# Moving two stores between the queues of SyncE and ScalarE, regrouping the context loads, and moving one small pair of GpSimd's instructions at the end of an attention and feed-forward kernel

## The chip, the cores and the metric

The kernel runs on one core of a Trainium2 chip. The metric is the device time of one execution in microseconds (us), lower is better. The engines are TensorE (PE), VectorE (DVE), ScalarE (ACT), GpSimd (POOL) and SyncE (SP), which only issues transfers. ACT issues transfers too, from its own instruction stream.

## What is computed

```python
def reference(x, ctx_1024, mask, weights, bias, weight_q, weight_scale, ffn_bias):
    q = layernorm(x)                                    # x: 8 x 512 x 512
    scores = einsum('bqd,bkd->bqk', q, ctx_1024) / 0.72
    attn = softmax(scores, axis=-1) * mask
    o = einsum('bqk,bkd->bqd', attn, ctx_1024) + bias
    x = x + einsum('bqd,de->bqe', o, weights)
    y = layernorm(x)                                    # then an int8-like product
    x_scale = max(amax(abs(y), -1), 1e-6) / 127.0
    y_q = clip(round(y / x_scale), -128, 127)
    return x + (y_q @ weight_q.T) * x_scale * weight_scale + ffn_bias
```

All is float32 but `weight_q`, which is int8. Each large product in float32 is made of three products of rounded parts: high by high, high by low, low by high.

## The kernel before

The 4096 rows are 32 tiles of 128 rows, four to a batch. The work is a pipeline over tiles that is written out by hand: every engine runs a function `step(base, d)` for tile `base + d`, and within one step it handles several tiles at different stages. Tiles 0 to 3 are the head, 4 to 27 the loop (24 steps, unrolled), 28 to 31 with some steps behind them the tail. Within a stream the order is the order of the code; between streams semaphores are waited for.

In step d of the loop:

- PE: scores of tile d (12 matmuls), `attend(d-2)` (12), `feed_forward(d-4)` (4), the product of context tile d+4 with the weights (12). 40 matmuls in all.
- DVE: turns the next context tile (`turn_ctx`, L1145), computes the quantisation's scalars (`gains`), takes the maximum of the scores (L1242), turns x blocks (L1145), multiplies by the mask (`masked`, L1254, writes `probs`), adds the residual (L1219), turns the probabilities (`turn_probs`, L1229, from the buffer `p_blocks`, which the trace shows as `wq_rows`), and splits and scales.
- ACT: rounds the context (L881), `round_integers` (L961) and `store_integers` (L973, writes `x_int`) for tile d-3, exponentials (L984), splits, sums, the normalised tile (L891), and its store `store_rows` (L912).
- POOL: the low parts (L1539, L1547), additions (L1566, L1592), inverse square roots (L1578), and `add_up(d-4)` (L1532), which writes the finished tile `out_tile`.

Two arrays go through DRAM to be turned. The normalised rows are written to `norm_rows` by ACT and read back in blocks by SP (`load_rows`, L499, 4 transfers). The probabilities are written to `prob_rows` (`store_probs`, L1020, on ACT) and read back by SP (`load_probs`, L540, 4 transfers, which wait for `prob_rows_stored`, that is for the store to have landed).

SP's step d in the loop, in order: `turn_integers(d-4)` (L548, a transposing transfer that waits for `x_int`), `load_rows(d+1)`, `load_x(d+4)` (L470), `load_mask(d+2)` (L503), `load_probs(d-1)`, half of the context load for a pair of tiles (`load_half_pair`, L490, 2 transfers of 128 KB in each step, the first half of a pair two steps ahead of its use), and `store_out(d-5)` (L554). SP is at its step d+1 while the others are in the second half of step d.

At the end, in the step after tile 31, POOL runs `inverse_deviation(31)` (L1575 and L1578), `add_ffn_bias(30)` (L1592), `add_up(28)` (L1532) and `add_ffn_bias(31)` (L1592). The inverse deviation of tile 31 goes into `gains(31)` on DVE (L1275 to L1283), and that into the rounding of the last tile (`round_last`, L1318 and L1324).

Of the kernel before, what the change touches and what calls it, by code (L numbers as in the profile page):

```python
# [37 lines left out]
P = 128  # L38
# [3 lines left out]
BLOCK = 32  # L42
QUADS = P // BLOCK
# [4 lines left out]
PER_BATCH = ROWS // P  # L48
# [15 lines left out]
TAIL = LOOP_FIRST + LOOPS * BODY  # L64
# [28 lines left out]
LAST = TILES - 1  # L93
# [3 lines left out]
def exists(base, n):  # L97

    return 0 <= base + n < TILES


def last_batch(base):

    return isinstance(base, int) and base == TAIL


def in_loop(base):

    return LOOP_FIRST <= base < TAIL
# [7 lines left out]
def slot(n, ring):  # L117

    return (PHASE + n) % ring


def wait_count(eng, sem, base, n):

    if isinstance(base, int):
        if base + n > 0:
            eng.wait_ge(sem, base + n)
    else:
        assert LOOP_FIRST + n > 0
        eng.wait_ge(sem, base + n)
# [58 lines left out]
def xattn_ffn_kernel(nc, x, ctx_rows, mask, weights, attn_bias, weight_q, weight_scale, ffn_bias, out):  # L188
    x_rows = x.rearrange("b s d -> (b s) d")
    ctx_flat = ctx_rows.rearrange("b s d -> (b s) d")  # L190
# [6 lines left out]
    with ExitStack() as stack:  # L197
# [52 lines left out]
        ctx_in = sb("ctx_in", [P, 4, D])  # L250
# [186 lines left out]
        def is_tile(base, n, tile):  # L437

            return isinstance(base, int) and base + n == tile
# [28 lines left out]
        def _(sp):  # L468
# [10 lines left out]
                    sp.dma_start(blocks.rearrange("i t (a c) -> i (t a) c", a=QUADS),  # L479
                                 rows[:, :, b * P:(b + 1) * P]).then_inc(loaded[k // 2], 16)  # L480

            def load_half_pair(base, n, h):


                wait_count(sp, ct_raw_ready, base, n - 4 + 2 - PER_BATCH)
                k = slot(n, 4)
                rows = ctx_flat[bass.ds((base + n) * P, 2 * P), :].rearrange("(a i) d -> i a d", i=BLOCK)
                for b in range(h * QUADS // 2, (h + 1) * QUADS // 2):
                    blocks = ctx_in[b * BLOCK:(b + 1) * BLOCK, k:k + 2, :]
                    sp.dma_start(blocks.rearrange("i t (a c) -> i (t a) c", a=QUADS),  # L490
                                 rows[:, :, b * P:(b + 1) * P]).then_inc(ctx_loaded[k // 2], 16)

            def load_rows(base, n, row):

                quads = norm_rows[bass.ds(row, P), :].rearrange("(a i) d -> i a d", i=BLOCK)
                wait_rows(sp, norm_rows_stored, base, n)
                for b in range(QUADS):
                    blocks = x_blocks[b * BLOCK:(b + 1) * BLOCK, slot(n, 4), :]
                    sp.dma_start(blocks.rearrange("i (a c) -> i a c", a=QUADS),  # L499
                                 quads[:, :, b * P:(b + 1) * P]).then_inc(x_blocks_loaded[slot(n, 2)], 16)  # L500
# [27 lines left out]
            def load_ffn_constants():  # L528
# [2 lines left out]
                sp.dma_start(wscale_wide[:, :], weight_scale.rearrange("(a d) -> a d", a=1).to_broadcast([P, D])) \  # L531
                    .then_inc(wscale_loaded, 16)

            def load_probs(base, n, row):

                quads = prob_rows[bass.ds(row, P), :].rearrange("(a i) d -> i a d", i=BLOCK)
                wait_bounced(sp, prob_rows_stored, base, n)
                for b in range(QUADS):
                    blocks = p_blocks[b * BLOCK:(b + 1) * BLOCK, slot(n, 2), :]
                    sp.dma_start(blocks.rearrange("i (a c) -> i a c", a=QUADS),  # L540
                                 quads[:, :, b * P:(b + 1) * P]).then_inc(p_blocks_loaded[slot(n, 2)], 16)
# [8 lines left out]
            def store_out(base, n, row):  # L550

                wait_count(sp, out_ready, base, n + 1)
                k = slot(n, 2)
                sp.dma_start(out_rows[bass.ds(row, P), :], out_tile[:, k, :]).then_inc(out_stored[k], 16)  # L554

            def step(base, d, row):

                bounced = in_loop(base)
                n = d - 4
                if exists(base, n) and (in_loop(base) or base + n < BY_PE):  # L560
                    turn_integers(base, n)
                n = d + 1
                if is_tile(base, n, BY_PE_ROWS):

                    sp.wait_ge(w_lo_ready, NT)
                    sp.wait_ge(bias_terms_ready, NT)
                if exists(base, n) and not is_tile(base, n, 1) and (not last_batch(base) or d == 0):
                    load_rows(base, n, row + n * P)
                n = d + 4
                if exists(base, n):  # L570

                    wait_count(sp, x1_ready, base, n - 8 + 1)
                    load_x(row + n * P, slot(n, 8))
                n = d + 2
                if exists(base, n):

                    wait_count(sp, probs_ready, base, n - 4 + 1)
                    load_mask(row + n * P, slot(n, 4))
                if is_tile(base, d, 1):
                    load_ffn_constants()  # L580
                    sp.wait_ge(wq_rows_ready, 1)
                    for o in range(NT):
                        sp.dma_start_transpose(wq_t[:, :, o * P:(o + 1) * P], wq_rows[:, o, :]) \
                            .then_inc(wq_turned, 16)
                if is_tile(base, d, PER_BATCH - 1):

                    sp.wait_ge(wq_turned, 16 * NT)
                if bounced:
                    load_probs(base, d - 1, row + (d - 1) * P)

                n = d + 6 - d % 2
                if exists(base, n) and base + n >= 2 * PER_BATCH:
                    load_half_pair(base, n, d % 2)
                n = d - 5
                if in_loop(base) and exists(base, n):
                    store_out(base, n, row + n * P)
                elif is_tile(base, n + 1, LAST):
                    store_out(base, n, row + n * P)
                    for h in range(2):

                        sp.wait_ge(last_out_ready, h + 1)
                        sp.dma_start(out_rows[LAST * P:TILES * P, half_of(h)], last_out[:, half_of(h)]) \
                            .then_inc(last_stored, 16)
                elif last_batch(base):
                    store_out(base, n, row + n * P)
                if last_batch(base) and d < 2:
                    load_rows(base, d + 2, row + (d + 2) * P)
# [269 lines left out]
        def _(act):  # L877
# [31 lines left out]
            def store_rows(base, n, row):  # L909

                wait_count(act, x_norm_ready, base, n + 1)
                act.dma_start(norm_rows[bass.ds(row, P), :], x_norm[:, slot(n, 2), :]).then_inc(norm_rows_stored[slot(n, 2)], 16)  # L912
# [29 lines left out]
            def step(base, d):  # L942
# [71 lines left out]
                    nc.scalar.activation(x1_neg[:, slot(n, 2), :], x1_of(base, n), ACT.Identity,  # L1014
                                         bias=meanvar2[:, slot(n, 4), 0:1], scale=-1.0).then_inc(x1_neg_ready, 1)

                def store_probs(n):

                    wait_count(act, probs_ready, base, n + 1)
                    act.dma_start(prob_rows[bass.ds((base + n) * P, P), :], probs[:, slot(n, 2), :]) \  # L1020
                        .then_inc(prob_rows_stored[slot(n, 2)], 16)

                def add_up_x1_squares(n):

                    wait_count(act, x1_neg_ready, base, n + 1)
# [3 lines left out]
                if is_middle(base, d):  # L1029
                    split_next_ctx(d + 4)  # L1030
                    if in_loop(base):
                        round_integers(d - 3)
                        store_integers(d - 3)
                    exponentials()
                    split_next_x()
                    add_up_x(base, d + 4)
                    if base + d < TAIL - 1:
                        store_probs(d)
                    if in_loop(base):
                        split_late_vw(d + 3)  # L1040
                        centre(d - 2)
                        split_bounced_probs(d - 1)
                        add_up_x1_squares(d - 2)
                    add_up_squares(base, d + 4)
                    normalise(base, d + 3)
                    store_rows(base, d + 3, (base + d + 3) * P)
                    return
                if is_tile(base, d, TAIL):
                    split_next_x()
# [424 lines left out]
        def _(pool):  # L1474
# [51 lines left out]
            def step(base, d):  # L1526
# [109 lines left out]
                if last_batch(base) and exists(base, d - 1):  # L1636
                    if is_tile(base, d - 1, TAIL):
                        inverse_deviation(d - 2)
                    if not is_tile(base, d - 1, LAST):
                        inverse_deviation(d - 1)  # L1640
                    if is_tile(base, d - 1, TAIL):
                        add_up(d - 4)
                        add_ffn_bias(d - 2)
                    else:
                        if is_tile(base, d - 1, LAST):
                            inverse_deviation(d - 1)
                        add_ffn_bias(d - 2)
                        add_up(d - 4)
                    if is_tile(base, d - 1, LAST):
                        add_ffn_bias(d - 1)  # L1650
                if is_tile(base, d - 2, LAST):
# [33 lines left out]
```

## Time and profile before

| | us |
|---|---|
| median of 3 runs | 320.97 (320.02 to 321.78) |
| the profiled execution | 320.97 |
| its span | 319.2 |
| PE busy | 309.6 (97%) |
| DVE, ACT, POOL busy | 262.5, 245.2, 259.2 |
| mean granted TensorE clock, share of full speed | 0.994 |

The span is what the profile covers; 1.8 us of the execution's own time lie around it. An engine's busy time is counted from its instructions; SP has none in this sense, so its load is read from the times of its transfers' issues and from its waits. "Landing" is the time from the start of an issue to the last of the transfer's completion marks.

### The profile page before, as it was taken

The numbers are of one execution on the slowest core, as the hardware profiler recorded it, in microseconds if no ns is written. First come the engines' busy times: TensorE is split into PE (matmuls) and PEld (weight loads), VectorE is DVE, ScalarE is ACT, GpSimd is POOL, SyncE is SP. The second block draws the span as 40 slices with busy tenths as digits, with TensorE's granted clock in tenths as the row PEclk, the third lists the DMA queues.
The fourth block names the chain that finished last, engine by engine and source line by source line (L and its number), as shares of the span: only waits on it lengthen the run. The fifth ranks groups of instructions, "written<-read, shape, count | busy, mean of one in ns | idle before, by whom it ended". The sixth has DMA issues, their size and how long they took to land.

```text
span 319.2 us, 5339 instructions
## 1 busy us (share of the span) xinstructions
PE 309.6 (97%) x1418; PEld 241.8 (76%) x1418; DVE 262.5 (82%) x565; ACT 245.2 (77%) x494; POOL 259.2 (81%) x362
## 2 busy tenths in 40 slices
PE   8999999999999999999999999999999999999964
PEld 7888867777777787777777777777777877776652
DVE  2988765889888888898888888988888888779794
ACT  5467877888988888889888888888888888766340
POOL 3274687898999988889899898899998889668593
PEclk9999999999999999999999999999999999999997
DMA  7996867899989899998998989878987984431112
GB/s 210 286 230 197 202 190 224 240 267 199 285 249 255 239 268 244 227 251 238 234 273 242 262 222 264 253 208 243 274 244 217 273 229 137 115 115 50 51 66 99
DMA packets 88173, 68.39 MB, mean 214 GB/s; under 512 B 25040, under 2 KB 67792, under 8 KB 88144
## 3 DMA queue, kind: packets, MB, share of 16 engines
q1 hardware_dynamic: 80368, 53.90, 64.5%
q10 hardware_dynamic: 7776, 14.16, 13.4%
q8 instruction: 11, 0.18, 0.2%
q14 instruction: 18, 0.15, 0.2%
HBM read 41.16 MB, written 22.54 MB: 200 GB/s over the span
## 4 chain that ended last, share of the span: by engine, by line
PE 80%; POOL 9%; issue 4%; DVE 3%; DMA 2%; ACT 1%; SPq 0%; DVEq 0%; POOLq 0%
PE ps_scores L639 7%; PE ps_scores L641 7%; PE ps_attn L641 7%; PE ps_scores L640 7%; PE ps_attn L640 7%; PE ps_attn L639 7%; PE ps_ffn L813 7%; PE ps_vw L641 4%; PE ps_vw L639 4%; PE ps_vw L640 4%; PE ps_ut L641 4%; PE ps_ut L639 4%; PE ps_ut L640 4%; POOL x_in L1566 2%; POOL xt_lo L1547 2%
## 5 line engine op out<-in xcount | busy, mean ns | idle before, releaser
L639 PE MATMUL ps_scores<-ct_hi,xt_hi 128*128 128x512 f32 x124 | 48.7, 393 | 0.6 <-POOL xt_lo L1547 0.5
L641 PE MATMUL ps_scores<-ct_hi,xt_lo 128*128 128x512 f32 x124 | 48.3, 389 | 0.0
L640 PE MATMUL ps_scores<-ct_lo,xt_hi 128*128 128x512 f32 x124 | 48.3, 389 | 0.0
L639 PE MATMUL ps_attn<-vw_hi,pt_hi 128*128 128x512 f32 x120 | 47.1, 392 | 0.0
L641 PE MATMUL ps_attn<-vw_hi,pt_lo 128*128 128x512 f32 x120 | 46.7, 389 | 0.0
L640 PE MATMUL ps_attn<-vw_lo,pt_hi 128*128 128x512 f32 x120 | 46.7, 389 | 0.0
L1566 POOL TENSOR_TENSOR x_in<-x_in,bias_w 128x512 f32<-128x512 f32 x32 | 41.6, 1299 | 0.7 <-issue 0.7
L1547 POOL TENSOR_TENSOR xt_lo<-xt_raw,xt_hi 128x512 fp32r<-128x512 f32 x29 | 37.3, 1286 | 4.3 <-ACT xt_hi L916 4.3
L1242 DVE TENSOR_REDUCE neg_max<-ps_scores 128x1 f32<-128x512 f32 x32 | 22.1, 690 | 22.0 <-PE ps_scores L641 21.9
L1532 POOL TENSOR_TENSOR out_tile<-ffn_out,x_plus 128x512 f32<-128x512 f32 x28 | 39.6, 1415 | 0.0
L1592 POOL TENSOR_TENSOR x_plus<-x,ffn_bias_wide 128x512 f32<-128x512 f32 x28 | 36.2, 1294 | 3.7
L1539 POOL TENSOR_TENSOR ct_lo<-ct_raw,ct_hi 128x512 fp32r<-128x512 f32 x28 | 36.8, 1314 | 2.8 <-ACT ct_hi L881 2.8
L881 ACT ACTIVATE ct_hi<-ct_raw 128x512 fp32r<-128x512 f32 x28 | 17.7, 633 | 21.1 <-DVE ct_raw L1145 20.6
L1145 DVE STREAM_TRANSPOSE xt_raw<-x_blocks 128x512 f32<-128x512 f32 x30 | 32.7, 1091 | 0.0
L813 PE MATMUL ps_ffn<-wq_t,xq_t 128*128 128x512 bf16 x120 | 31.1, 382 | 0.8 <-ACT xq_t L955 0.7
L1145 DVE STREAM_TRANSPOSE ct_raw<-ctx_in 128x512 f32<-128x512 f32 x28 | 30.8, 1101 | 0.0
L891 ACT ACTIVATE x_norm<-x_in,norm 128x512 f32<-128x512 f32 x32 | 25.8, 805 | 4.9 <-POOL norm L1514 4.9
L1014 ACT ACTIVATE x_neg<-x,meanvar 128x512 f32<-128x512 f32 x31 | 22.4, 722 | 9.0 <-DVE meanvar L1223 6.4
L1219 DVE SCALAR_TENSOR_TENSOR x<-ps_attn,inv_sum,x_in 128x512 f32<-128x512 f32 x27 | 20.2, 749 | 9.8 <-PE ps_attn L641 9.8
L639 PEld LDWEIGHTS ps_scores<-ct_hi,xt_hi 128*128 128x128 f32 x124 | 23.3, 188 | 6.5 <-POOL xt_lo L1547 1.7
L961 ACT ACTIVATE x_round<-x_neg,round_magic,neg_gain 128x512 f32<-128x512 f32 x31 | 25.3, 815 | 3.6 <-DVE neg_gain L1283 3.6
L639 PE MATMUL ps_vw<-w_hi,ct_hi 128*128 128x512 f32 x64 | 27.6, 431 | 0.0
(187 smaller groups left out, 828.0 us busy)
## 6 DMA issues: line engine op xcount, KB each, us to landing
x_in<-in_x_dram SPq DMA_DIRECT2D x32, 256.0 KB, 3.5
mask_in<-in_mask_BxSxS_fk_dram SPq DMA_DIRECT2D x32, 256.0 KB, 4.0
out_dram<-out_tile SPq DMA_DIRECT2D x31, 256.0 KB, 3.9
norm_rows<-x_norm ACTq DMA_DIRECT2D x30, 256.0 KB, 3.6
x_blocks<-norm_rows SPq DMA_DIRECT2D x120, 64.0 KB, 2.7
ctx_in<-in_ctx_dram SPq DMA_DIRECT2D x56, 128.0 KB, 3.8
prob_rows<-probs ACTq DMA_DIRECT2D x24, 256.0 KB, 2.7
wq_rows<-prob_rows SPq DMA_DIRECT2D x96, 64.0 KB, 3.3
```

The costliest lines, as they stand in the source:

```text
L639: nc.tensor.matmul(bank_, lhs_hi(t), rhs_hi(t), start=(t == 0), stop=False)
L640: nc.tensor.matmul(bank_, lhs_hi(t), rhs_lo(t), start=False, stop=False)
L641: last = nc.tensor.matmul(bank_, lhs_lo(t), rhs_hi(t), start=False, stop=(t == NT - 1))
L813: last = nc.tensor.matmul(ffn_bank(base, n)[:, :], xq_t[:, slot(n, 2), t, :], wq_t[:, t, :], start=(t == 0), stop=(t == NT - 1))
L891: nc.scalar.activation(x_norm[:, slot(n, 2), :], x_in[:, slot(n, 8), :], ACT.Identity, bias=norm1[:, k, 1:2], scale=norm1[:, k, 0:1]).then ...
L961: nc.scalar.activation(x1_round[:, slot(n, 2), :], x1_neg[:, slot(n, 2), :], ACT.Identity, bias=round_magic[:, 0:1], scale=col(neg_gain, n ...
L1145: nc.vector.transpose(into.rearrange("p t (a i) -> p t a i", a=QUADS), blocks.rearrange("p (a j t) -> p t a j", a=QUADS, t=NT)).then_inc(r ...
L1532: nc.gpsimd.tensor_tensor(out_tile[:, slot(n, 2), :], ffn_out[:, slot(n, 2), :], x1_plus_of(base, n), ALU.add).then_inc(out_ready, 1)
L1539: nc.gpsimd.tensor_tensor(ct_lo[:, batch_of(n), :, j * P:(j + 1) * P], ct_raw[:, slot(n, 2), :, :], ct_hi[:, batch_of(n), :, j * P:(j + 1) ...
L1547: nc.gpsimd.tensor_tensor(flat(xt_lo[:, slot(n, 2), :, :]), flat(xt_raw[:, slot(n, 2), :, :]), flat(xt_hi[:, slot(n, 2), :, :].bitcast(F32 ...
L1566: nc.gpsimd.tensor_tensor(x_in[:, slot(d, 8), :], x_in[:, slot(d, 8), :], bias_w[:, :], ALU.add).then_inc(x_plus_ready, 1)
L1592: nc.gpsimd.tensor_tensor(into, x1_of(base, n), ffn_bias_wide[:, :], ALU.add).then_inc(x1_plus_ready, 1)
```

## The change

1. `store_probs` goes from ACT's stream to SP's, where it stands for tile d-1 behind `load_rows` and ahead of `load_x`, `load_mask` and `load_probs` of the same tile.
2. `store_out` in the loop goes from the end of SP's step to the end of ACT's, for tile d-4, behind `store_rows`. It waits for POOL's `out_ready`.
3. The context of a pair of tiles is loaded by four transfers at the start of SP's step d (d + 4 even), for tiles d+4 and d+5, where it was two transfers near the end of every step.
4. At the end, POOL's `inverse_deviation(31)` goes behind `add_ffn_bias(30)` and `add_up(28)`.

```diff
@@ SP @@
+            def store_probs(base, n, row):
+                wait_count(sp, probs_ready, base, n + 1)
+                sp.dma_start(prob_rows[bass.ds(row, P), :], probs[:, slot(n, 2), :]) \
+                    .then_inc(prob_rows_stored[slot(n, 2)], 16)
...
             def step(base, d, row):
                 bounced = in_loop(base)
+                n = d + 4
+                if n % 2 == 0 and exists(base, n) and not is_tile(base, n, PER_BATCH) \
+                        and not is_tile(base, n, PER_BATCH + 2):
+                    wait_count(sp, ct_raw_ready, base, n - 4 + 2 - PER_BATCH)
+                    load_blocks(ctx_in, ctx_flat, row + n * P, n, 2, ctx_loaded)
...
                     load_rows(base, n, row + n * P)
+                if bounced:
+                    store_probs(base, d - 1, row + (d - 1) * P)
...
                 if bounced:
                     load_probs(base, d - 1, row + (d - 1) * P)
-                n = d + 6 - d % 2
-                if exists(base, n) and base + n >= 2 * PER_BATCH:
-                    load_half_pair(base, n, d % 2)
                 n = d - 5
-                if in_loop(base) and exists(base, n):
-                    store_out(base, n, row + n * P)
-                elif is_tile(base, n + 1, LAST):
+                if is_tile(base, n + 1, LAST):
...
-                elif last_batch(base):
+                elif last_batch(base) and d > 0:
                     store_out(base, n, row + n * P)
@@ ACT @@
-                    if base + d < TAIL - 1:
-                        store_probs(d)
...
                     store_rows(base, d + 3, (base + d + 3) * P)
+                    if in_loop(base):
+                        n = d - 4
+                        wait_count(act, out_ready, base, n + 1)
+                        act.dma_start(out_rows[bass.ds((base + n) * P, P), :], out_tile[:, slot(n, 2), :]) \
+                            .then_inc(out_stored[slot(n, 2)], 16)
@@ POOL @@
                     else:
-                        if is_tile(base, d - 1, LAST):
-                            inverse_deviation(d - 1)
                         add_ffn_bias(d - 2)
                         add_up(d - 4)
+                    if is_tile(base, d - 1, LAST):
+                        inverse_deviation(d - 1)
```

On SP, two steps of the loop before (in the trace the buffer that the probabilities are read into carries the name `wq_rows`; an odd and an even step read alike):

```order
106 L548 DMA_TRANSPOSE xq_t<-x_int 128x4x128 [waits x1_int_ready]
107 L499 DMA x_blocks<-norm_rows 32x4x128 [waits norm_rows_stored0]
108 L499 DMA x_blocks<-norm_rows 32x4x128 x3
109 L470 DMA x_in<-in_x_dram 128x512 [waits x1_ready]
110 L503 DMA mask_in<-in_mask_BxSxS_fk_dram 128x512 [waits probs_ready]
111 L540 DMA wq_rows<-prob_rows 32x4x128 [waits prob_rows_stored0]
112 L540 DMA wq_rows<-prob_rows 32x4x128 x3
113 L490 DMA ctx_in<-in_ctx_dram 32x8x128 [waits ct_raw_ready]
114 L490 DMA ctx_in<-in_ctx_dram 32x8x128
115 L554 DMA out_dram<-out_tile 128x512 [waits out_ready]
```

The same engine now, the end of an odd step and an even one:

```order
46 L526 DMA prob_rows<-probs 128x512 [waits probs_ready]
47 L470 DMA x_in<-in_x_dram 128x512 [waits x1_ready]
48 L492 DMA mask_in<-in_mask_BxSxS_fk_dram 128x512 [waits probs_ready]
49 L535 DMA wq_rows<-prob_rows 32x4x128 [waits prob_rows_stored0]
50 L535 DMA wq_rows<-prob_rows 32x4x128 x3
51 L479 DMA ctx_in<-in_ctx_dram 32x8x128 [waits ct_raw_ready]
52 L479 DMA ctx_in<-in_ctx_dram 32x8x128 x3
53 L543 DMA_TRANSPOSE xq_t<-x_int 128x4x128 [waits x1_int_ready]
54 L488 DMA x_blocks<-norm_rows 32x4x128 [waits norm_rows_stored1]
55 L488 DMA x_blocks<-norm_rows 32x4x128 x3
56 L526 DMA prob_rows<-probs 128x512 [waits probs_ready]
```

The store of the probabilities now stands three places ahead of the load that waits for it, a full pair of context tiles stands ahead of the transpose in each second step, and no output store is left.

On ACT, around the border of two steps of the loop now (before, the row of `out_dram` is not there, and a row `DMA prob_rows<-probs` follows the row of `ps_xt,x_sum`):

```order
100 L909 DMA norm_rows<-x_norm 128x512 [waits x_norm_ready]
101 L1039 DMA out_dram<-out_tile 128x512 [waits out_ready]
102 L878 ACTIVATE ct_hi<-ct_raw 128x4x128 [waits ct_raw_ready]
103 L958 ACTIVATE x_round<-x_neg,round_magic,neg_gain 128x512 [waits neg_gain_ready]
104 L970 ACTIVATE x_int<-x_round 128x512 [waits x1_round_ready]
105 L981 ACTIVATE ps_scores,prob_sum<-ps_scores,neg_max 128x512 [waits neg_max_ready]
```

The output's store, with its wait for POOL, now stands ahead of the context's rounding and of the integers.

On POOL, the end of the program before:

```order
357 L1532 TENSOR_TENSOR out_tile<-ffn_out,x_plus 128x512 [waits out_stored1,x1_plus_ready,ffn_out_ready]
358 L1575 TENSOR_TENSOR var_eps<-meanvar,eps 128x1 [waits meanvar2_ready]
359 L1578 TENSOR_TENSOR rstd<-var_eps,minus_half 128x1 [waits var_eps2_ready]
360 L1592 TENSOR_TENSOR ctx_in<-x,ffn_bias_wide 128x512 [waits x1_ready]
361 L1532 TENSOR_TENSOR out_tile<-ffn_out,ctx_in 128x512 [waits out_stored0,x1_plus_ready,ffn_out_ready]
362 L1592 TENSOR_TENSOR ct_raw<-ctx_in,ffn_bias_wide 128x512 [waits last_x1_ready]
```

And now:

```order
357 L1526 TENSOR_TENSOR out_tile<-ffn_out,x_plus 128x512 [waits out_stored1,x1_plus_ready,ffn_out_ready]
358 L1586 TENSOR_TENSOR ctx_in<-x,ffn_bias_wide 128x512 [waits x1_ready]
359 L1526 TENSOR_TENSOR out_tile<-ffn_out,ctx_in 128x512 [waits out_stored0,x1_plus_ready,ffn_out_ready]
360 L1569 TENSOR_TENSOR var_eps<-meanvar,eps 128x1 [waits meanvar2_ready]
361 L1572 TENSOR_TENSOR rstd<-var_eps,minus_half 128x1 [waits var_eps2_ready]
362 L1586 TENSOR_TENSOR ct_raw<-ctx_in,ffn_bias_wide 128x512 [waits last_x1_ready]
```

Two additions of a whole tile moved ahead of the last tile's inverse deviation.

## Rows read from the trace of the kernel before

**Rows 1.** The page's parts 1 and 4: engines' busy time; the last chain's shares.

```profile
PE 309.6 (97%) x1418; PEld 241.8 (76%) x1418; DVE 262.5 (82%) x565; ACT 245.2 (77%) x494; POOL 259.2 (81%) x362
...
PE 80%; POOL 9%; issue 4%; DVE 3%; DMA 2%; ACT 1%; SPq 0%; DVEq 0%; POOLq 0%
```

**Rows 2.** Busy time by stretch: head, loop, tail, one step (last: clock, DMA share, GB/s).

```profile
0.00:50.60 50.60, 48.49 (x238) 40.28 (x238) 37.45 (x68) 32.79 (x63) 28.36 (x58) 1.00 0.83 216
50.60:268.60 218.00, 217.92 (x960) 169.75 (x961) 186.32 (x406) 187.11 (x385) 197.31 (x269) 1.00 0.89 243
268.60:319.20 50.60, 43.18 (x222) 31.74 (x220) 38.74 (x92) 25.26 (x47) 33.56 (x38) 0.96 0.29 89
146.00:155.08 9.08, 9.08 (x42) 7.07 (x41) 7.82 (x18) 7.78 (x17) 8.27 (x13) 1.00 0.89 247
```

**Rows 3.** SP's timeline, one step: start us, duration us, engine, line, transfer, count.

```profile
145.33 1.21 SPq L548 DMA_TRANSPOSE xq_t<-x_int  x1
146.59 2.04 SPq L499 DMA_DIRECT2D x_blocks<-norm_rows  x4
148.68 0.51 SPq L470 DMA_DIRECT2D x_in<-in_x_dram  x1
149.23 0.43 SPq L503 DMA_DIRECT2D mask_in<-in_mask_BxSxS_fk_dram  x1
149.70 1.86 SPq L540 DMA_DIRECT2D wq_rows<-prob_rows  x4
151.61 0.92 SPq L490 DMA_DIRECT2D ctx_in<-in_ctx_dram  x2
152.58 0.56 SPq L554 DMA_DIRECT2D out_dram<-out_tile  x1
154.39 1.20 SPq L548 DMA_TRANSPOSE xq_t<-x_int  x1
```

**Rows 4.** SP's waits from 55 to 266 us: total, times, longest.

```profile
SPq L546 <- ACT x_int L973: 19.1, 20, 1.6
SPq L540 <- DMA prob_rows<-probs: 3.0, 3, 1.3
SPq L490 <- DVE ct_raw L1145: 1.0, 3, 0.4
SPq L499 <- DMA norm_rows<-x_norm: 1.0, 2, 0.8
SPq L554 <- POOL out_tile L1532: 0.9, 1, 0.9
```

**Rows 5.** Transfers issued from 55 to 266 us: count, KB each, median landing.

```profile
prob_rows<-probs ACTq DMA_DIRECT2D x23, 256.0 KB, 2.8
x_in<-in_x_dram SPq DMA_DIRECT2D x23, 256.0 KB, 3.4
...
wq_rows<-prob_rows SPq DMA_DIRECT2D x92, 64.0 KB, 3.3
```

**Rows 6.** The same view from 279 to 292 us, where few transfers run.

```profile
out_dram<-out_tile SPq DMA_DIRECT2D x2, 256.0 KB, 2.0
```

**Rows 7.** Timeline of POOL, ACT and DVE around the border of two steps.

```profile
150.97 1.43 POOL L1532 TENSOR_TENSOR out_tile<-ffn_out,x_plus 128x512 f32<-128x512 f32 x1
...
151.55 0.35 ACTq L912 DMA_DIRECT2D norm_rows<-x_norm  x1
...
152.29 0.63 ACT L881 ACTIVATE ct_hi<-ct_raw 128x512 fp32r<-128x512 f32 x1 [0.77 <-DVE ct_raw L1145]
...
155.24 0.65 DVE L1254 TENSOR_TENSOR probs<-ps_scores,mask_in 128x512 f32<-128x512 f32 x1
```

**Rows 8.** POOL's timeline near the end.

```profile
306.29 0.19 POOL L1575 TENSOR_TENSOR var_eps<-meanvar,eps 128x1 f32<-128x1 f32 x1 [0.26 <-DVE meanvar L1310]
306.56 0.55 POOL L1578 TENSOR_TENSOR rstd<-var_eps,minus_half 128x1 f32<-128x1 f32 x1
307.08 1.28 POOL L1592 TENSOR_TENSOR ctx_in<-x,ffn_bias_wide 128x512 f32<-128x512 f32 x1
308.31 1.27 POOL L1532 TENSOR_TENSOR out_tile<-ffn_out,ctx_in 128x512 f32<-128x512 f32 x1
309.54 1.31 POOL L1592 TENSOR_TENSOR ct_raw<-ctx_in,ffn_bias_wide 128x512 f32<-128x512 f32 x1
```

**Rows 9.** DVE's timeline there.

```profile
307.72 0.21 DVE L1275 TENSOR_SCALAR q_range<-abs_max,rstd 128x1 f32<-128x1 f32 x1
...
308.41 1.32 DVE L1318 TENSOR_SCALAR x_round<-x_neg,neg_gain 128x256 f32<-128x256 f32 x1
309.76 1.24 DVE L1324 TENSOR_SCALAR x_int<-x_round 128x256 bf16<-128x256 f32 x1
310.92 0.34 DVE L1318 TENSOR_SCALAR x_round<-x_neg,neg_gain 128x256 f32<-128x256 f32 x1
311.30 0.29 DVE L1324 TENSOR_SCALAR x_int<-x_round 128x256 bf16<-128x256 f32 x1
```

More of the change, by code:

```diff
@@ L480, in load_blocks @@
                                  rows[:, :, b * P:(b + 1) * P]).then_inc(loaded[k // 2], 16)
[L482 to L491, printed above, removed]
             def load_rows(base, n, row):
@@ L1015, in centre @@
                                          bias=meanvar2[:, slot(n, 4), 0:1], scale=-1.0).then_inc(x1_neg_ready, 1)
[L1017 to L1021, printed above, removed]
                 def add_up_x1_squares(n):
```

## The prediction, made before the changed kernel ran

> **What bounds the kernel now.** I read the busy times and the chain that ended last first [rows 1], then the busy times by stretch [rows 2], then SP's own timeline and waits [rows 3, 4], since most of the change is on SP, which has no busy time on the page. PE is busy 97% and carries 80% of the chain. In the loop it is busy 217.92 of 218.00 us [rows 2]: 24 steps of 9.08 us without a gap. So nothing that only relieves another engine can shorten the loop. What the change can do there is to make another engine or queue slower than 9.08 us a step. In one step DVE is busy 7.82, ACT 7.78 and POOL 8.27 us [rows 2]. SP's step, from transpose to transpose, is issues from 145.33 to 153.14 us, 7.81 us in all, and then a wait until 154.39 us for the integers [rows 3]. Over the stretch from 55 to 266 us (23.2 steps) SP's waits come to 19.1 + 3.0 + 1.0 + 1.0 + 0.9 = 25.0 us [rows 4], 1.08 us a step, so SP works about 8.00 us a step. It is nearly as full as POOL. The transfers' engines are busy 89% [rows 2].
>
> **Part 1 and 2 on SP: the store of the probabilities comes, the output's goes.** The output's store takes 0.56 us [rows 3] away. The new store is a transfer of the same 256 KB as x's, whose issue takes 0.51 us [rows 3]. That alone is a gain of 0.05 us. The new thing is a wait. The load of the probabilities needs the store landed. Before, ACT issued the store right behind DVE's product at 155.24 to 155.89 us [rows 7], and SP came to the load nearly 3 us later: it waited in 3 of 23 steps, 3.0 us together [rows 4]. Now the store is issued by SP behind the four loads of rows, at the place where x's load stands (148.68 us in the step shown, 3.35 us behind the transpose's start [rows 3]), and only two issues follow it ahead of the dependent load. Store, x and mask take about 0.5 us each, so the wait is W = L - 1.5 us, where L is the store's landing time.
>
> L is not in the trace for this place, so it is bounded. From below: a store of 256 KB that meets no other transfer lands in 2.0 us [rows 6]. From above: x's load, which holds this very place in the queue, lands in 3.4 us at the median [rows 5]. The store of the same bytes on ACT's queue, in the same half of the step, lands in 2.8 us [rows 5]. I take 2.8, since it is the same transfer under the same load, only some 1.8 us earlier (155.9 against 154.39 + 3.35 = 157.7 us [rows 3, 7]). Then W = 1.3 us.
>
> SP's step becomes 8.00 - 0.56 + 0.51 + W = 7.95 + W, which is 6.45 + L. It equals PE's 9.08 at L = 2.63. With L = 2.8 it is 9.25, 0.17 us a step above PE, 3.9 us over 23 steps. With 2.0 it is 8.45 and all is hidden; with 3.4 it is 9.85, 0.77 a step, 17.7 us in all. (The waits for rows and context in the 1.08 us may partly stay; that would add up to 2.0 us over the loop.)
>
> Not all of a lag becomes PE's. Behind SP's late load stands DVE's turn of the probabilities, then ACT's and DVE's split, and PE's attention behind that. DVE has 9.08 - 7.82 = 1.26 us idle a step [rows 2], which takes up a constant lateness once, not one that grows. So 3.9 - 1.3 = **+2.6 us** in the loop; from 0 to 16.4 for the ends of L. Queued behind the waiting SP are the four loads of probabilities (1.86 us), in each second step the pair of context tiles, and the transpose of the integers.
>
> One rule speaks against counting a wait at all. The Trainium skill ("Trainium Kernel Development and Optimization", Key Constraints) says that transfers issued from SP, ACT and POOL all run on the same 16 DMA engines, and that issuing from several engines saves only the sequencers' issue time. By that alone the swap would be worth 0.56 - 0.51 = 0.05 us a step on SP, hidden under PE, and the sum would be 321.2. The rows say that the place in an in-order stream matters as well [rows 3, 4]; the second rival below is that outcome.
>
> **Part 2 on ACT.** ACT now waits for POOL's sum, which ends at 150.97 + 1.43 = 152.40 us, while its store of the rows is issued by 151.90 [rows 7]. With 0.35 us for the issue it goes on at about 152.8 where it began the context's rounding at 152.29: 0.5 us late. It had idled 0.77 us there for DVE's turn [rows 7], so the new wait begins within that idle time and outlasts it by 0.5. The integers, and so SP's transpose, come up to 0.5 us later. ACT idles 9.08 - 7.78 = 1.30 us a step in all [rows 2], so it makes up the 0.5 within the step. Cost nothing while that idle time covers it, else 0.5 us a step, 12 us over the loop. A store issued from ACT no longer follows the product, which frees one issue there and moves no engine's work. I take zero.
>
> **Part 3.** The same four transfers per pair at 0.46 us each [rows 3], 1.84 us in each second step in place of 0.92 in every one: no change in SP's sum. They move closer to their use: the pair for tiles d+4 and d+5 is issued at the start of SP's step d, and DVE turns tile d+4 at the start of its own step d, some 5 us later, against 3.4 to 3.8 us of landing for loads of this kind (the nearest row is x's 3.4 [rows 5]). It holds if SP isn't late, and loses by as much as SP lags beyond 1 to 2 us. That is the same lag as above and is not counted twice. In the head, tile 8's pair moves a step later, to a place where DVE has idle time behind it. Cost zero, up to 1 us.
>
> **Part 4.** The inverse deviation of the last tile ended at 307.11 us, and DVE's scalars began at 307.72 [rows 8, 9]. Now two additions of 1.28 and 1.27 us go first. They can start when the addition before ended, at 306.03 (306.29 less the 0.26 idle [rows 8]): 306.03 + 1.23 + 1.23 is about 308.5, then 0.78 to the end of the inverse deviation at 309.3. DVE's scalars begin 1.6 us later. But the two long instructions behind them, 1.32 and 1.24 us for what takes 0.34 and 0.29 us a moment later, each end about 0.15 us behind the end of one of POOL's additions (309.58 and 310.85) [rows 8, 9]: they were held up by POOL. Now the rounding starts at 308.41 + 1.6 = 310.0, and POOL's last addition runs from 309.3 to 310.6. One hold-up remains, to about 310.75, then 0.29 + 0.34 + 0.29 us with gaps of 0.03: the last half is ready at 311.8 instead of 311.59. **+0.2 us**; the ends are 0 and +1.6, the latter if DVE isn't freed as assumed.
>
> **Sum.** Own time of the profiled execution 320.97 (span 319.2 and 1.8 around it), which is also the median of the runs: 320.97 + 2.6 + 0.2 = **323.8 us**.
>
> **Rivals.**
> First, SP far over the limit: the store lands as x's load does, 3.4 us, since it queues behind the same loads of rows. For it: the same place in the same queue, DMA engines 89% busy. Against it: a store alone lands in 2.0 [rows 6], and a slower SP thins out the traffic. Time: 320.97 + 16.4 + 0.2 = 337.6; with 3.0 us it is 320.97 + 8.5 - 1.3 + 0.2 = 328.4.
>
> Second, no change, the other side: the wait only takes the place of the wait for the integers. It decides at L = 2.63 us. For it: ACT's store no longer competes while the rows are loaded, and the output's store is out of SP's queue ahead of it; SP has 1.08 us to give, and W at L = 2.5 is 1.0. Against it: the long issues, as single steps show them, then find no idle time. Time: 320.97 + 0.2 = 321.2.
>
> Third, ACT's wait for POOL becomes the bound: POOL's sum releases ACT, ACT's split releases POOL. POOL has only 9.08 - 8.27 = 0.81 us idle a step. If half a microsecond a step isn't taken up: 320.97 + 12 + 0.2 = 333.2. Against it: ACT waits again at two later places of the step.
>
> Fourth, faster, by thinner traffic in the head or an earlier end of the output's stores. PE has 50.60 - 48.49 = 2.1 us of gaps in the head [rows 2] and those are not waits for the loads moved here. Time 319.2 at best.
>
> **How the numbers follow.** Forecast case (322.6 to 327): 0.38. SP far over the limit (above 327): 0.13. ACT's bound: 0.04. No change: 0.40. Faster: 0.05. A measurement of this kernel tells 0.5%, 1.6 us, from no change. Slower by more: 0.38 + 0.13 + 0.04 = 0.55, within: 0.40, faster: 0.05. The range leaves out the upper part of the first rival and the third: 320.3 to 331.
>
> **What would show it.** SP's waits for its own store of probabilities, about 1.3 us in each of 24 steps, and nearly no wait for the integers left; the store's landing near 2.8 us; the loop's step at 9.1 to 9.3 us with small gaps of PE ahead of the attention or the scores; DVE waiting for the loads of probabilities or of context. In the tail, DVE's scalars about 1.6 us later against the step before, and the last integers 0.2 later. Wrong if the loop stays at 218.0 us (the wait is hidden), or if SP's waits on the integers are still near 1 us. It would be wrong in kind if PE's gaps were released by ACT's rounding or POOL's low parts and not by SP's loads.

## The result, and the profile after

The changed kernel takes 328.86 us (median of 4 runs, 327.06 to 330.95) against 320.93 for the kernel before, a ratio of 1.026 (95% interval 1.021 to 1.031): 2.6% slower. The direction was forecast, and the time lies in the range, but the forecast of 323.8 had 2.8 us of loss where there are 7.9. One of the four executions each of e5 and e11 below was of a slow state of the chip (328.02 and 335.13 us); it counts in their medians and not in their ratios.

The page of the changed kernel, its parts 1 and 4, and the group with the largest gap on PE (busy us, mean ns, idle us before and who ended it):

```profile
PE 311.9 (95%) x1418; PEld 239.5 (73%) x1418; DVE 261.0 (80%) x565; ACT 240.6 (74%) x494; POOL 259.3 (79%) x362
...
SPq 24%; DMA 22%; POOL 15%; ACT 11%; issue 9%; PE 9%; DVE 7%; ACTq 1%; POOLq 0%; DVEq 0%
...
L636 PE MATMUL ps_attn<-vw_hi,pt_hi 128*128 128x512 f32 x120 | 47.9, 399 | 3.6 <-DVE pt_lo L1123 3.6
```

The chain was 80% PE [rows 1]; now PE has 9% of it, and SP's issues and the transfers have 46%. PE's new gaps stand ahead of the attention and are ended by DVE's low part of the turned probabilities, which is what comes through DRAM. They hold only 3.6 us of the loss; PE's busy time in the loop, too, is longer than before, 221.79 against 217.92 us [rows 2] for the same matmuls at the full clock. The loop, from the first scores of tile 4 to those of tile 28, by the view of busy times by stretch:

```profile
51.74:277.15 225.41, 221.79 (x961) 168.33 (x961) 184.77 (x404) 181.41 (x382) 196.35 (x264) 1.00 0.87 234
```

225.41 us for 24 steps, 9.39 each, where it was 9.08 [rows 2]. The whole difference of the spans (326.6 - 319.2 = 7.4) is there: 225.41 against the 218.06 that the same two instructions are apart before, 7.35 us. Head and tail change by +1.06 (51.74 against 50.68 us at the loop's begin) and -0.96 (46.86 against 47.82 us from the loop's end to the end of the last instruction), which cancel.

SP's waits from 55 to 274 us (total, times, longest):

```profile
SPq L535 <- DMA prob_rows<-probs: 22.5, 23, 1.5
SPq L541 <- ACT x_int L970: 5.3, 10, 1.3
SPq L488 <- DMA norm_rows<-x_norm: 1.3, 3, 0.6
SPq L479 <- DVE ct_raw L1139: 0.4, 1, 0.4
```

The wait for the store stands in every step, 0.98 us each, and the wait for the integers has shrunk from 19.1 us [rows 4] to 5.3. The transfers' medians, from 55 to 270 us:

```profile
prob_rows<-probs SPq DMA_DIRECT2D x23, 256.0 KB, 2.3
x_in<-in_x_dram SPq DMA_DIRECT2D x23, 256.0 KB, 4.1
...
wq_rows<-prob_rows SPq DMA_DIRECT2D x90, 64.0 KB, 3.5
norm_rows<-x_norm ACTq DMA_DIRECT2D x22, 256.0 KB, 4.1
out_dram<-out_tile ACTq DMA_DIRECT2D x22, 256.0 KB, 4.3
```

The store lands in 2.3 us, near the 2.0 of a lone one [rows 6], not in the 2.8 that I took. By my own sum (6.45 + 2.3 = 8.75 us a step) nothing should have been lost. The trace has more on SP than that sum: from 60 to 260 us it waits 0.98 us a step for its store, its issues take 8.17 us where I had 7.95, and 0.24 us go to other waits. SP's own part, 9.15 us, is 0.07 above PE's 9.08, which is 1.7 us over 24 steps, and the loop lost 7.35; the other waits stand for the rest. So SP has no slack left, but its own sum is not the whole explanation. The waits of the other engines name the second part:

```profile
ACT ct_hi L878 <- POOL out_tile L1526: 30.4, 23, 1.4
DVE probs L1248 <- ACT ps_scores L981: 26.3, 27, 1.3
POOL var_eps L1569 <- ACT ps_ct L1017: 18.2, 25, 2.0
...
DVE pt_raw L1223 <- DMA wq_rows<-prob_rows: 10.5, 11, 1.7
```

ACT waits for POOL's sum in all but one step of the loop. And the chain that ended last, followed through part of one turn (start us, us, what), shows how one lateness becomes the next:

```profile
169.41 3.55 DMA wq_rows<-prob_rows
...
172.98 0.72 DVE pt_raw L1223
...
174.26 0.72 ACT ps_ct L1017 x2
...
175.32 0.54 POOL rstd L1572
175.87 1.41 POOL out_tile L1526
...
177.30 0.39 ACTq L1039
...
177.73 0.63 ACT ct_hi L878
178.36 0.72 ACT x_round L958
...
179.10 0.64 ACT x_int L970
...
179.81 1.20 SPq L543
```

Read it as a ring: the last load of the probabilities lands late; DVE turns them late; ACT, in order behind that, takes its sum of squares late; POOL's inverse deviation waits for it and POOL's sum of the output comes behind; ACT waits for that sum to store it, and only then makes the integers; SP waits for the integers and has rows, store and probabilities behind them. From 169.41 to 179.81 us it is 10.4 us. From SP's transpose to its last load of probabilities the step shown earlier in the same chain took 169.41 - 162.04 = 7.4 us. Together 17.8 us for a ring that spans two steps, where PE gives 18.16. This turn alone would not have made the kernel late. The step ahead of it in the same chain did, and it is SP's own, 11.13 us from transpose to transpose:

```profile
150.91 1.20 SPq L543 DMA_TRANSPOSE xq_t<-x_int  x1
...
158.21 3.73 SPq L479 DMA_DIRECT2D ctx_in<-in_ctx_dram  x4
162.04 1.19 SPq L543 DMA_TRANSPOSE xq_t<-x_int  x1
```

The four issues of a context pair took 3.73 us here, 1.48 and 1.18 of them in two single issues, where the next pair's four took 2.22. With its own sum at PE's step, SP has no slack for such an issue, and the ring, with 0.4 us to spare over two steps, hardly makes up for it.

### The profile page after: what moved, and what is told of

Read it like the earlier page. It is cut to its first block, busy times and chain, and to the rows that moved or that the text cites. A ratio compares the mean times of both kernels' runs of the same rounds, so it can differ in the third digit from the quotient of the medians.

```text
span 326.6 us, 5339 instructions
## 1 busy us (share of the span) xinstructions
PE 311.9 (95%) x1418; PEld 239.5 (73%) x1418; DVE 261.0 (80%) x565; ACT 240.6 (74%) x494; POOL 259.3 (79%) x362
## 4 chain that ended last, share of the span: by engine, by line
SPq 24%; DMA 22%; POOL 15%; ACT 11%; issue 9%; PE 9%; DVE 7%; ACTq 1%; POOLq 0%; DVEq 0%
DMA prob_rows<-probs 10%; DMA wq_rows<-prob_rows 8%; SPq L488 8%; SPq L535 7%; POOL out_tile L1526 5%; SPq L543 5%; SPq L479 4%; ACT x_round L958 2%; ACT ps_ct L1017 2%; POOL rstd L1572 2%; DVE pt_raw L1223 2%; ACT ct_hi L878 2%; ACT x_int L970 2%; POOL x_in L1560 2%; DMA norm_rows<-x_norm 1%
## 5 line engine op out<-in xcount | busy, mean ns | idle before, releaser
L636 PE MATMUL ps_attn<-vw_hi,pt_hi 128*128 128x512 f32 x120 | 47.9, 399 | 3.6 <-DVE pt_lo L1123 3.6
L1248 DVE TENSOR_TENSOR probs<-ps_scores,mask_in 128x512 f32<-128x512 f32 x32 | 22.0, 687 | 26.7 <-ACT ps_scores L981 26.3
L636 PEld LDWEIGHTS ps_attn<-vw_hi,pt_hi 128*128 128x128 f32 x120 | 22.5, 188 | 11.0 <-DVE pt_lo L1123 6.5
L638 PEld LDWEIGHTS ps_scores<-ct_hi,xt_lo 128*128 128x128 f32 x124 | 23.3, 188 | 4.9
```

The lines of the kernel that those rows point to most:

```text
L636: nc.tensor.matmul(bank_, lhs_hi(t), rhs_hi(t), start=(t == 0), stop=False)
L638: last = nc.tensor.matmul(bank_, lhs_lo(t), rhs_hi(t), start=False, stop=(t == NT - 1))
```

## The experiments

Each is compared with the kernel before on the same chip; ratios carry their 95% intervals. Theory S: SP's own sum of issues and waits exceeds PE's step. Theory R: the ring above does.

| label | edit | us | ratio to before |
|---|---|---|---|
| the change | all four parts | 328.86 | 1.026 (1.021 to 1.031) |
| e1 | part 1 alone | 334.04 | 1.039 (1.033 to 1.044) |
| e2 | part 2 alone | 320.33 | 1.000 (0.997 to 1.003) |
| e3 | part 3 alone | 320.38 | 0.999 (0.996 to 1.002) |
| e4 | parts 1 and 2 | 327.58 | 1.019 (1.012 to 1.026) |
| e5 | the change, ACT's output store later | 324.94 | 1.010 (1.005 to 1.015) |
| e6 | the change, a half pair between mask and probabilities | 337.18 | 1.052 (1.047 to 1.056) |
| e7 | the change, store directly ahead of its load | 382.98 | 1.194 (1.187 to 1.200) |
| e8 | part 4 alone | 320.55 | 0.999 (0.996 to 1.002) |
| e9 | the change, transpose behind the store | 324.24 | 1.009 (1.006 to 1.013) |
| e10 | part 1 alone, transpose behind the store | 321.51 | 1.004 (1.001 to 1.006) |
| e11 | e6 and e5 together | 330.66 | 1.025 (1.017 to 1.034) |
| e12 | e9 and e5 together | 321.66 | 1.003 (1.000 to 1.006) |

**One part at a time.** The edits of e1, e2, e3 and e8 are the parts of the diff, each put into the kernel before; e4 leaves `load_half_pair` as it was.

> Part 1 alone: SP stores the probabilities ahead of its loads of x, mask and probabilities; the output's store stays on SP, context in halves as before. Theory S (SP's own sum decides): SP works 8.00 us a step before; plus 0.5 us issue and a wait of 1.0 us (22.5 us over 23 steps in the changed kernel) is 9.5 us, 0.4 above PE's 9.08: about +8 us, 329. Theory R (a ring: SP late, DVE's turn late, ACT, POOL's sum, ACT's wait for that sum, the integers, SP again; it needs ACT's wait too): 0 to +3 us, 321 to 324.

> Part 2 alone: ACT stores the output at the end of its step and waits for POOL's sum; the probabilities' store stays on ACT. S: SP is relieved by 0.56 us a step, no change (within 0.5 us). R: no change, since SP isn't late. Rival A (ACT's wait of 0.5 us a step is itself the bound): up to +12 us, 333.

> Part 3 alone: context loaded in whole pairs at the start of every second step of SP. S: the sum on SP is unchanged, no change (within 1 us). Rival U (uneven steps: 1.84 us of issues ahead of the transpose in every second step, so SP is late there): +1 to +3 us.

> Parts 1 and 2 without 3: the two stores swapped, context still in halves. S with the measured wait of 1.0 us: SP's sum is 7.95 + 1.0 = 8.95 us, under 9.08: 0 to +2 us. R: ring closed whatever the grouping of context: +5 to +8 us, 326 to 329. U (whole pairs are what makes the swap cost): 0 to +1.

> Part 4 alone: the last tile's inverse deviation behind two additions. By the prediction +0.2 us (321.0), by the trace of the changed kernel 0.0; if DVE were not freed from a hold-up: +1.6, 322.4.

e1 alone costs more than the whole change. Its loop and SP's waits from 60 to 260 us:

```profile
51.28:278.99 227.71, 223.68 (x961) 167.63 (x962) 185.69 (x404) 183.31 (x382) 196.53 (x264) 1.00 0.89 232
```

```profile
SPq L546 <- DMA prob_rows<-probs: 22.4, 21, 2.1
```

SP has no other wait left: it works or waits for its store all the time, and its chain has 47% on SP. The sum for it, 8.00 + 0.51 and a measured wait of 22.4 / 21 = 1.07, is 9.58 us a step; the loop runs at 227.71 / 24 = 9.49. Here theory S holds, to 0.1 us. e2, e3 and e8 alone cost nothing that can be measured, so ACT's wait and the grouping of the loads harm only in company, if at all. With part 2 beside part 1 (e4) SP is relieved of the output's store, and the loss falls from 13.4 to 6.9 us of median, not to zero as the sum of 8.95 would have it. That alone does not speak against S, for the issues took longer than the sum has them. Each kernel's step (the loop over 24) taken apart, by SP's waits from 60 to 260 us; what is left is its issues (each rounded):

| us a step | issues | wait for the store | own part | other waits | step |
|---|---|---|---|---|---|
| before | 8.11 | 0.14 | 8.25 | 0.84 | 9.09 |
| the change | 8.17 | 0.98 | 9.15 | 0.24 | 9.39 |
| e1 | 8.43 | 1.06 | 9.49 | 0 | 9.49 |
| e4 | 8.16 | 1.03 | 9.19 | 0.11 | 9.30 |
| e5 | 8.00 | 1.16 | 9.16 | 0.06 | 9.22 |
| e6 | 7.88 | 0.05 | 7.93 | 1.81 | 9.73 |
| e7 | 7.49 | 4.04 | 11.53 | 0 | 11.53 |

In e4 the own part is 0.11 us above PE's step and the step 0.22. What tells R from S are e5 and e6. What part 3 adds to e4 (328.86 against 327.58) is inside the intervals, and stays open.

**ACT's wait.**

```diff
@@ ACT @@
                     add_up_x(base, d + 4)
+                    if in_loop(base) and exists(base, d - 5):
+                        n = d - 5
+                        wait_count(act, out_ready, base, n + 1)
...
                     store_rows(base, d + 3, (base + d + 3) * P)
-                    if in_loop(base):
-                        n = d - 4
-                        wait_count(act, out_ready, base, n + 1)
...
```

> The changed kernel, but ACT stores the output of tile d-5 behind the sums of the next step, where POOL has long been done, so ACT doesn't wait for POOL. Theory S (SP's queue with its wait decides): still slow, 326 to 329 us. Theory R (ACT's wait for POOL closes the ring that carries SP's lateness back to the integers): most of the loss goes, 321 to 324.

In this kernel `store_rows` stays; only the output's store moves, and tile 23 goes back to SP. More than half of the loss goes by the ratios (1.026 to 1.010, the intervals are apart), and 4.2 of the loop's 7.35 us in the profiled executions (221.25 against 225.41). The wait of ACT for POOL, which costs nothing alone, is a link of what is lost. Something else changed with it: the loads of the probabilities land in 2.8 us at the median, from 60 to 260 us, and not in 3.5, so a part of the gain may come by that way. SP still waits 25.2 us for its store between 60 and 260 us and only 1.2 for anything else, and SP has 35% of the chain: what is left fits theory S.

**SP's wait, covered and uncovered.**

```diff
@@ e6: no pair at the start of the step; load_mask, then @@
+                n = d + 6 - d % 2
+                if exists(base, n) and base + n >= 2 * PER_BATCH:
+                    load_half_pair(base, n, d % 2)
                 if bounced:
                     load_probs(base, d - 1, row + (d - 1) * P)
@@ e7: store_probs taken from behind load_rows, and @@
                 if bounced:
+                    store_probs(base, d - 1, row + (d - 1) * P)
                     load_probs(base, d - 1, row + (d - 1) * P)
```

> The changed kernel, but the context is loaded in halves again and the half stands between the mask's load and the loads of the probabilities, so 0.95 us of issues that are needed anyway fill SP's wait. S: SP's wait of 1.0 us a step falls to about 0.1, SP works about 8.0 us a step, and the loss goes: 320.5 to 322. R: the ring is only shorter by nothing (the store's landing is still in it, and the half's issues with it): 325 to 328.

> The changed kernel, but the store of the probabilities stands directly ahead of their loads, behind the loads of x and mask. The wait is then the whole landing less the issue, 2.3 to 2.9 in place of 1.0 us: S: 1 to 1.5 us more a step over 24 steps, 350 to 365 us. If the wait didn't matter: 329.

e7 is the dose for theory S. Its only wait on SP from 60 to 260 us:

```profile
SPq L535 <- DMA prob_rows<-probs: 70.0, 17, 6.0
```

The store lands in 3.9 us there (median, behind the loads of x and mask), and the mean wait is 4.0 us a step, where I had expected 2.3 to 2.9 and so a smaller loss: the landing was mis-sized. The sum, 7.95 + 4.0, is 12.0 us a step; the loop runs at 276.72 / 24 = 11.53, since the issues took 7.5. So S holds here to 0.5 us: SP does nothing but issue and wait for its store.

e6 refutes S as the only cause, and I had expected it to cure the kernel. SP's wait for its store is nearly gone, and it is idle for other reasons, from 60 to 260 us:

```profile
SPq L552 <- ACT x_int L978: 29.7, 19, 3.0
SPq L499 <- DMA norm_rows<-x_norm: 7.4, 9, 1.4
SPq L546 <- DMA prob_rows<-probs: 1.0, 4, 0.3
```

With 38.1 us of waits over 20.6 steps, 1.9 a step, SP isn't full, and yet the kernel loses 16 us. The chain of e6:

```profile
150.11 4.92 DMA wq_rows<-prob_rows
...
158.49 5.65 DMA norm_rows<-x_norm
...
169.85 5.89 DMA wq_rows<-prob_rows
...
175.77 0.72 DVE pt_raw L1231
...
178.65 1.41 POOL out_tile L1534
...
180.08 0.34 ACTq L1047
...
181.84 0.64 ACT x_int L978
...
182.54 1.20 SPq L554
```

From 169.85 us on it is the same ring, longer: the half pair's 256 KB stand ahead of the probabilities in SP's queue, and their loads end 5.89 us after the last issue, against 3.55 above. From there to the transpose it is 12.7 us, and back to the last load, at 189.72, 7.2: 19.9 us for two steps, 9.9 each. These are long landings; the median of the same loads went from 3.5 only to 4.0 us, so the bytes ahead in the queue explain a part of the longer ring, and the rest of its length stays open. The fill that was free for SP's stream lay on the ring's path.

The turn ahead of it took another way and as long: from the last load at 150.11 over DVE's turn to ACT's normalised rows, whose store landed in 5.65 us, to SP's loads of these rows and the last load at 169.85. This second ring passes neither POOL's sum nor the integers. PE's granted clock also fell to its lower level (0.50 of full speed) from 179.6 to 183.0 us, after PE had been busy 1.76 of the 3.6 us before, and again from 241.0 to 244.4; that costs at most 3.4 of e6's 16 us.

> The pair-covers kernel (SP idle 1.5 us a step, two-step ring of about 20 us) without ACT's wait for POOL. R: the ring loses ACT's store issue and the wait for POOL's sum, some 0.9 to 2 us of 20 over two steps: 0.45 to 1 us a step, 11 to 24 us of time, so 321 to 327. If ACT's wait is no link of it: 336.

In e11 ACT's wait is taken out of the first ring, and 6.5 us of median come back (337.18 to 330.66; the intervals are apart): 0.27 us a step, 0.54 over the ring's two steps, where I had expected 0.9 at least. The loads of the probabilities land as late as in e6 (medians 3.9 and 4.0 us), so here the gain is that of the wait. It is a link of the ring, but not the only way round: SP's waits for the integers fall from 29.7 to 17.1 us and those for the rows rise from 7.4 to 15.9 (60 to 260 us), which is the second ring.

**Both at once.**

```diff
                 n = d - 4
-                if exists(base, n) and (in_loop(base) or base + n < BY_PE):
+                if exists(base, n) and not in_loop(base) and base + n < BY_PE:
                     turn_integers(base, n)
...
                     store_probs(base, d - 1, row + (d - 1) * P)
+                if in_loop(base) and exists(base, d - 4):
+                    turn_integers(base, d - 4)
```

> The changed kernel, but in the loop SP issues the transpose of the integers behind the store of the probabilities and not ahead of the rows. Its 1.2 us of issue, needed anyway, then fill SP's wait for the store (S: SP works about 8.1 us a step), and the store no longer stands behind the wait for the integers (R: the ring from the integers to the loads of the probabilities is shorter by rows and store, some 4 us). Both give 320.5 to 322. Rival T (the 16 DMA engines' traffic is what makes landings long, whoever waits): still 325 or more.

> Part 1 alone, with the same move of the transpose. S: the sum on SP falls from 9.5 to 8.0 + 0.5 + 0 = 8.5 us a step, so the 12 to 13 us of loss go: 320.5 to 322. T: 328 or more.

> The changed kernel with the transpose behind the store (as in the ninth kernel) and without ACT's wait for POOL (as in the fifth). If what is left of the ninth's loss (324.2 against 320.5) is the ring through ACT's wait: 320.5 to 321.5. If it is the whole context pairs or the traffic: 323.5 to 324.5. PE's 9.08 us a step bound it from below, so none of it beats the kernel before by more than 0.5 us.

In e10 this one move brings the loss down from the 13.4 us of e1 to 1.0: SP's 1.2 us of issue now fill the wait, and the store doesn't stand behind the wait for the integers. The move does both at once, and no run separates the two. The same bytes are moved, so the traffic by itself was not the cause. In e9 the loss is 3.7 us in place of the change's 7.9, and with ACT's store moved as well (e12) the kernel is at 1.003 (1.000 to 1.006), no longer told from the kernel before; the intervals of e9 and e12 just overlap. All of e12's stores but the output of tile 23 are on the same engines as the change's, and only the places differ. SP's waits of e12 from 60 to 260 us:

```profile
SPq L488 <- DMA norm_rows<-x_norm: 16.6, 14, 1.7
SPq L535 <- DMA prob_rows<-probs: 4.8, 8, 0.8
```

No version is faster than the kernel before. In e2, e3, e8, e10 and e12 the scores of tiles 4 and 28 begin 218.06 us apart in the profiled execution, as before the change, which is PE's own time. In e9 they are 218.96 us apart, but its profiled execution (320.71) is the fastest of nine, 3.5 us under their median; what is left of its loss is not in that trace.

## Why the prediction came out as it did

- **What bounds the kernel.** Right: PE's 9.08 us a step, and SP, with 1.08 us to spare, nearly as full as POOL.
- **Part 1, SP's sum.** The mechanism was right: SP's own step, with the wait for its store in it, sets the time where SP has no other wait (9.58 against 9.49 in e1, 12.0 against 11.53 in e7), and it stands at PE's step in the changed kernel. The terms were mis-sized. L, "I take 2.8", is 2.3, and with it the sum gives 8.75 us and no loss; why the store lands sooner was not tested. Against that, the mean wait is 0.98 us and not 2.3 - 1.5 = 0.8, and the issues took 8.17 and not 7.95. The own part of 9.15 is 1.7 us over the loop where I had 3.9, so the forecast's sign from this term rests on two errors that partly cancel, which is luck.
- **Not all of a lag becomes PE's, 1.26 us of DVE once.** Not tested by itself.
- **Part 2 on ACT, "I take zero".** This is the step that failed. Alone it is zero (e2). Beside part 1 it closes the ring, and 4 to 5 of the 7.9 us hang on it (e5), less what the earlier landing of the loads there gave. I had asked whether ACT makes up its 0.5 us within its step, and not what comes back round to SP over two steps. The third rival, ACT's wait as the bound at 333, had the link but as a bound of its own, with 0.04.
- **Part 3, zero.** Right alone (e3); in company it is not told apart from zero (e4). But the slow step shown above, 11.13 us, is one with a pair's four issues in it.
- **Part 4, +0.2 us.** The two additions went first and DVE's scalars came 1.7 us late, as forecast, and DVE made it up. The views of DVE and POOL in the changed kernel:

```profile
317.81 0.21 DVE L1269 TENSOR_SCALAR q_range<-abs_max,rstd 128x1 f32<-128x1 f32 x1 [1.70 <-POOL rstd L1572]
...
318.50 0.57 DVE L1312 TENSOR_SCALAR x_round<-x_neg,neg_gain 128x256 f32<-128x256 f32 x1
319.11 0.29 DVE L1318 TENSOR_SCALAR x_int<-x_round 128x256 bf16<-128x256 f32 x1
319.32 0.35 DVE L1312 TENSOR_SCALAR x_round<-x_neg,neg_gain 128x256 f32<-128x256 f32 x1
319.70 0.29 DVE L1318 TENSOR_SCALAR x_int<-x_round 128x256 bf16<-128x256 f32 x1
```

The rounding takes 0.57 and 0.29 us where it took 1.32 and 1.24 [rows 9]; POOL's last addition ran from 317.67 to 318.93. The last integers end 18.03 us after the last tile's scores begin, against 18.05 before. Measured 0.0, and e8 gives 0.999 (0.996 to 1.002).
- **The second rival (the wait is hidden).** SP's wait for the integers shrank as it said, but its time came only in e10 and e12, once the order was changed. The rule of the Trainium skill ("Trainium Kernel Development and Optimization", Key Constraints) that the issuing engine matters for issue time alone would have had 321.2; with 1.026 measured, and 1.003 for the same stores on the same engines in other places (e12), the place in the stream decides here.
- **The range and the chances.** 328.86 lies in the range because the upper part of L's bounds was in it, for a reason that was not the one at work. That it holds is luck.

## What to carry to other kernels

Where a change moves a wait into an in-order queue, add up that queue's step, but also follow the wait's consumers until the path comes back to the queue, and compare the length of that ring with the number of steps that it spans. A wait that costs nothing alone can be a link of such a ring and cost time once another change has taken the slack: part 2 alone cost nothing, and beside part 1 it did. And a wait is best filled with work that adds no bytes ahead of the next loads on the ring: the transpose's issue, which had stood ahead of them before, did it; the context's halves, which had stood behind them, made it worse. A queue whose own part equals the bound engine's step has no slack for a single long issue, though its average fits.

## What was not expected of the hardware

- In these runs a landing went more by what stood ahead in the same queue than by the load of the 16 engines. They are busy 87% in the changed kernel's loop and 65% in e7's (60 to 260 us), and yet the 256 KB store landed in 2.3 us in the one, behind loads of 64 KB, and in 3.9 in the other, behind two loads of 256 KB. The loads of the probabilities, with 256 KB of context more ahead of them (e6), went from 3.5 to 4.0 us at the median and to 5.9 in the step shown.
- Instructions of DVE that read and write SBUF alone took 1.32 and 1.24 us beside POOL's additions, and 0.57 and 0.29 when only the first met one [rows 8, 9]. The Trainium skill ("GPSIMD Engine Reference", Specifications) lists SBUF interfaces shared with VectorE, with contention for DVE instructions in a 2-port perf mode or with two SBUF inputs. The trace agrees with 1.32 against 0.34 us for the same instruction, though it does not show the mode.
- PE's granted clock stood at the lower of its two levels (1.2 GHz) from 311.6 to 315.0 us in the profile before, after PE had waited 1.76 and 0.30 us for the last integers. Four products there took 1.91 us together. In the changed kernel's profile the same waits, 1.74 and 0.31 us, were followed by the full level, and the four took 1.03. That is the 0.96 us of the tail; it belongs to the single execution and not to the change: e3 and e8, whose profiles show the full level there, have tails of 46.84 and 46.85 us, as the changed kernel has 46.86.
